# Computing the general path's flag in the last encoder layer, and branching on it ahead of the network's warm-ups and first transposes

## The chip, the cores and the metric

The kernel runs on the 8 cores of one Trainium2 chip. Each core works alone on one of the eight batches: no core waits for another. A run's time is the device time of the slowest core, in microseconds (us). The engines are named TensorE (PE; PEld is its weight load, PEldq its sequencer), VectorE (DVE), ScalarE (ACT), GpSimd (POOL) and SyncE (SP). Each has its own program; they meet through semaphores.

## What is computed

For each batch `x` of 1024 tokens with 128 features the reference does (cut):

```python
x = x + _layernorm(_L0_attn_ref(_layernorm(x), ...))     # four encoder layers
x = x + _layernorm(_L0_ffn_ref(_layernorm(x), ...))      # gated network

# one encoder layer, of L = 4
h = _layernorm(x, ln1_s, ln1_b)
q, k, v = h @ Wq + bq, h @ Wk + bk, h @ Wv + bv
x = x + (linear_attention(q, k, v) @ Wo + bo)
h = _layernorm(x, ln2_s, ln2_b)
x = x + relu(h @ W1 + b1) @ W2 + b2
# after the last layer: _layernorm(x, lnf_s, lnf_b)

# the network: weights w are -1, 0 or 1, times a scale per output
h = silu(x @ w1.T * s1) * (x @ w2.T * s2)
h = gelu(h @ h1.T * sh1)
h = gelu(h @ h2.T * sh2)
y = h @ w3.T * s3
```

## The kernel before

The 1024 tokens of a core are worked in 4 segments of 256 (`SEGS`), or 2 tiles of 512 (`TILES`). The state `xc` is held with features on the partitions. A product is made exact enough by splitting each operand into a high and a low part (`hhi` and `hlo`, `whi` and `wlo`): three matmuls for one product.

The network's weights are whole numbers for the inputs of the reference, so their low parts `flo` are zero, and the third matmul can be left out. The kernel doesn't take this on trust. Over the layers VectorE reduces each slot of `flo` to its largest absolute value (`dve_low_max`, into `lomax`), then turns the eleven values into 0 or 1 (`dve_nonzero`, L371). TensorE adds them over the partitions with a matmul with ones (`pe_flag`, L716, bank `FLAG`), and VectorE reduces the sums to one integer, `flag` (`dve_flag`, L376). TensorE's program loads the flag into a register (`value_load`, L1436) and branches (`pe.If`, L1437): `pe_network(flo)` is the general path with the third matmul, `pe_network(None)` the one without. With these inputs the flag is 0 and the second is run.

Each engine's program is written out by hand as a list of calls, and nothing reorders it. `rlo_done`, `flag_done` and the like are semaphores; `wait_ge` puts a wait ahead of the engine's next instruction. What sets the order around the change:

- In the last layer TensorE does the products with `W2`, by segments (`pe_w2_seg`), and between them `pe_final(s)` (L733), the products for the final norm of segment `s`: two with `gfin` from `xc`, and two that sum the squares in `sq`. `pe_final(3)` waits for `x_ready[3]` and `sq_done[3]`; ScalarE makes both in `act_last_state` (L420, L421).
- From those, the norms between the encoder and the network are worked on VectorE, with the roots on ScalarE or GpSimd: `dve_u`, `act_ru`, `dve_x1` (the sum with `x`, semaphore `x1_done`), `act_rx`, `dve_xn` (semaphore `xn_done`). Segments 0 and 1 go first; 2 and 3 are finished inside the network.
- `pe_xnt(s)` (L826) transposes `xn`; `act_xhi` and `dve_xlo` make its high and low parts, for which the first matmul of the network (`pe_gated`, L849) waits.
- `pe_warm_up(n)` (L534) is `n` matmuls of ones with ones, of no use but to keep TensorE busy. `KEEP_WARM` is 8. A float32 matmul stands in the trace as two records, so 8 warm-ups are 16.

Of the kernel before, what the change touches and what calls it, by code (L numbers as in the profile page):

```python
# [21 lines left out]
SPT = NT // SEG  # L22
# [51 lines left out]
def encoder_ffn(nc, x, consts, embed, wpack, vecs, brow, fpack, out):  # L74
    with ExitStack() as ctx:
# [112 lines left out]
        KEYVALUE = (3, 0, 7, 4)  # L188
        DEN, OUT, W2OUT = (3, 0, 7, 4), (6, 3, 0, 2), (0, 0, 4, 5)
        Q = (1, 5)  # L190
        KVSUM, MBANK, CONSTS, FLAG, WARM = 2, 6, 7, 4, 5

        BLOCKS = ((0, 2, 3, 1), (0, 2, 3, 1))
        FOLD_COLS = (slice(OQ, OW1), slice(OW1, OW2))
# [169 lines left out]
        def dve_low_max(slots):  # L364

            dve = nc.vector
            for k in slots:
                dve.wait_ge(flo_done, k + 1)
                dve.tensor_reduce(lomax[:, k:k + 1], flo[:, k * NT:(k + 1) * NT], AXIS.X, ALU.max, apply_absolute_value=True).then_inc(lomax_done, 1)
# [164 lines left out]
        def pe_warm_up(n):  # L534


            for _ in range(n):
                nc.tensor.matmul(bank(WARM)[:, 0:P], ones[:, :], ones[:, :], start=True, stop=True)
# [449 lines left out]
        def dve_out(s):  # L988
# [3 lines left out]
                last = dve.scalar_tensor_tensor(ob[:, xcols(c)], yt(c), ry[:, c:c + 1], xt[:, c, :], ALU.mult, ALU.add)  # L992
            last.then_inc(ob_done, 1)

        def pe_network(lo):
            pe_gated(0, lo, range(KB))
            pe_hidden1(0, lo, range(KB - 1))
            pe_xnt(2)
            pe_xnt(3)
            pe_hidden1(0, lo, range(KB - 1, KB), range(2))  # L1000
            pe_gated(1, lo, range(2))

            pe_hidden1(0, lo, range(KB - 1, KB), range(2, KB))
            pe_gated(1, lo, range(2, KB))
            pe_hidden1(1, lo, range(2), range(2))
            pe_hidden1(1, lo, range(2), range(2, KB))
            pe_hidden1(1, lo, range(2, KB))
            pe_hidden2_first(lo)
            pe_hidden2(1, lo, range(2))
            pe_down(0, lo)  # L1010
            pe_hidden2(1, lo, range(2, 3))
            pe_out_tokens(0)
            pe_out_tokens(1)
            pe_hidden2(1, lo, range(3, KB))
            pe_down(1, lo)
            pe_out_tokens(2)
            pe_out_tokens(3)

        with nc.Block() as block:
# [196 lines left out]
            @block.vector  # L1216
            def _(dve):
                dve_stats0(0)
                dve_stats0(1)
                dve_aggregate0(0)  # L1220
                dve_aggregate0(1)
                dve_stats0(2)
                dve_norm0(0)
                dve_norm0(1)
                dve_stats0(3)
                dve_aggregate0(2)
                dve_aggregate0(3)
                dve_embed(0)
                dve.wait_ge(cst_in, 16)
                dve.wait_ge(vec_in, 16)  # L1230
                folds(dve, 0)
                dve_plus(0)
                dve_embed(1)
                dve_norm0(2)
                dve_norm0(3)
                dve_fold_add(0, 0)
                for l in range(L):
                    new = f_slots(l - 1) if l >= 1 else ()
                    old = f_slots(l - 2) if l >= 2 else ()
                    if l > 0:  # L1240
                        dve_add_ffn(l - 1, 2)
                        dve_row_sums(l)
                    dve_hi(2 * l, 0)
                    if l > 0:
                        dve_hi(2 * l, 1)
                        dve_add_ffn(l - 1, 3)
                        lo(dve, 2 * l, 0)
                        if l == 1:
                            folds(dve, 3)
                            dve_plus(3)  # L1250
                        dve_low_max(old[2:3])
                    else:
                        dve_embed(2)
                        dve_embed(3)
                        dve_qkv_lo(0)
                        dve_hi(0, 1)
                    if l == 0:
                        dve_constants()
                        lo(dve, 0, 0)
                        dve_fold_add(0, 1)  # L1260
                    dve_hi(2 * l, 2)
                    dve_low_max(old[3:])
                    if l == 0:
                        dve_row_sums(0)
                    if l == 1:
                        dve_final_scales()
                    dve_hi(2 * l, 3)
                    dve_kp(l, 0)
                    full(dve, 2 * l, 3)
                    dve_kp(l, 1)  # L1270
                    lo(dve, 2 * l, 3)
                    dve_qp(l, 0)
                    if l == 0:
                        dve_plus(1)
                    dve_kp(l, 2)
                    dve_kp(l, 3)
                    dve_qp(l, 1)
                    dve_kv_masks(l)
                    if l < L - 1:
                        dve_fold_add(l + 1, 0)  # L1280
                    dve_kvt(l)
                    if l == 0:
                        folds(dve, 2)
                        dve_plus(2)
                    dve_low_max(new[:1])
                    dve_qz(l, 0)
                    dve_kvo(l)
                    dve_qz(l, 1)
                    dve_qz(l, 2)
                    dve_add_attn(l, 0)  # L1290
                    dve_add_attn(l, 1)
                    dve_qz(l, 3)
                    dve_add_attn(l, 2)
                    dve_square(2 * l + 1, 2)
                    dve_add_attn(l, 3)
                    dve_hi(2 * l + 1, 0)
                    dve_square(2 * l + 1, 3)
                    dve_hi(2 * l + 1, 1)
                    dve_hi(2 * l + 1, 2)
                    lo(dve, 2 * l + 1, 1)  # L1300
                    dve_hi(2 * l + 1, 3)
                    if l < L - 1:
                        dve_fold_add(l + 1, 1)
                    dve_low_max(new[1:] if l == L - 1 else new[1:2])
                    dve_relu_lo(l, 0)
                    dve_relu_lo(l, 1)
                    dve_add_ffn(l, 0)
                    dve_add_ffn(l, 1)
                dve_add_ffn(L - 1, 2)
                dve_nonzero()  # L1310

                for s in range(SPT):
                    dve_u(s)
                    dve_u_stats(s)
                for s in range(SPT):
                    dve_x1(s)
                    dve_x1_stats(s)
                dve_xn(0)
                dve_xn(1)
                dve_flag()  # L1320
                dve_u(2)
                dve_u(3)
                dve_xlo(0)
                dve_xlo(1)
                dve_u_stats(2)
                dve_u_stats(3)
                dve_gate(0, 0)
                dve_gate(0, 1)
                dve_x1(2)
                dve_gate(0, 2)  # L1330
                dve_x1_stats(2)
                dve_gate(0, 3)
                gate_lo(dve, 0, 2)
                dve_x1(3)
                gate_lo(dve, 0, 3)
                dve_x1_stats(3)
                dve_xn(2)
                dve_xn(3)
                dve_xlo(2)
                dve_xlo(3)  # L1340
                dve_gate(1, 0)
                dve_gate(1, 1)
                gate_lo(dve, 1, 0)
                dve_gate(1, 2)
                dve_gate(1, 3)
                gate_lo(dve, 1, 2)
                gate_lo(dve, 1, 3)
                for t in range(TILES):
                    dve_hidden_lo(t, ghi, glo, g1_done, g1lo_done)
                dve_hidden_lo(0, ahi, alo, g2_done, g2lo_done)  # L1350
                dve_hidden_lo(1, ahi, alo, g2_done, g2lo_done, range(KB - 1))
                dve_y_stats(0)
                dve_hidden_lo(1, ahi, alo, g2_done, g2lo_done, range(KB - 1, KB))
                dve_out(0)
                dve_out(1)
                dve_y_stats(1)
                dve_out(2)
                dve_out(3)

            @block.tensor  # L1360
            def _(pe):
# [12 lines left out]
                for l in range(L):  # L1374
# [46 lines left out]
                    if l < L - 1:  # L1421
                        pe_var(2 * l + 2, 0)
                        pe_var(2 * l + 2, 1)
                    if l == L - 1:
                        pe_final(0)
                        pe_final(1)
                    pe_w2_seg(l, 3, l == L - 1)
                pe_final(2)
                pe_flag()
                pe_final(3)  # L1430
                pe_warm_up(KEEP_WARM)
                pe_xnt(0)
                pe_xnt(1)
                pe.wait_ge(flag_done, 1)
                pe_warm_up(KEEP_WARM // 2)
                general = pe.value_load(flag[0:1, 0:1], min_val=0, max_val=P)  # L1436
                with pe.If(general > 0):  # L1437
                    pe_network(flo)
# [47 lines left out]
```

## Time and profile before

| | us |
|---|---|
| median of 3 runs | 207.83 |
| lowest and highest run | 207.03, 208.42 |
| span of the profiled execution (slowest core, core 3) | 207.7 |
| spans of the eight cores in it | 204.1 to 207.7 |
| TensorE busy with matmuls | 178.5 (86%) |
| VectorE busy | 159.9 (77%) |
| ScalarE busy | 129.1 (62%) |
| GpSimd busy | 89.8 (43%) |

The profile is of one execution, taken by the hardware profiler, and times in it are counted from the span's start. The encoder takes the first 140 us, the final norm of segments 0 and 1 the next 10, the network the rest. Busy shares are means over all of that; the change touches only the stretch between 136 and about 160 us. Matmuls are pipelined and the ends of their records are modelled, so the distance between two starts is a better measure of what one takes than its duration. The granted clock is that of TensorE: 1.00 is 2.4 GHz, 0.50 is 1.2 GHz.

### The profile page before, as it was taken

How to read it: one execution, taken by the hardware profiler on the slowest of the kernel's cores; microseconds unless marked ns; L12 is line 12 of the kernel's file. 1: busy time of each engine (PE TensorE's matmuls, PEld its weight loads, DVE VectorE, ACT ScalarE, POOL GpSimd, SP SyncE). 2: the span in 40 equal slices, each digit the busy share in tenths (PEclk: the TensorE clock that was granted, in tenths of full speed). 3: DMA queues.
4: the chain of work that ended last, by engine and by line, in shares of the span. 5: the costliest groups of instructions: out<-in, count | busy, mean ns of one | idle time of the engine just before them, and what ended most of it. 6: DMA issues, size and time to landing. Idle time of an engine off the chain costs nothing.

```text
span 207.7 us, 3094 instructions; the slowest of 8 cores (204.1 to 207.7 us)
## 1 busy us (share of the span) xinstructions
PE 178.5 (86%) x954; PEld 146.9 (71%) x954; DVE 159.9 (77%) x366; ACT 129.1 (62%) x308; POOL 89.8 (43%) x105
## 2 busy tenths in 40 slices
PE   8369689899788999978899959899939998999971
PEld 8149587789666789857689756689937766888850
DVE  1556969997989998889998988997956847555264
ACT  2234636687666778766677747574717258999661
POOL 8343820859825768934858931920033402000020
PEclk9856969999999999999999999999996999999999
DMA  5999204000003100000000000000000000000002
GB/s 113 256 314 326 111 3 118 35 1 3 2 0 108 43 5 0 0 2 0 3 0 0 3 0 0 2 0 5 0 6 0 3 0 0 0 3 2 0 24 77
DMA packets 2618, 8.13 MB, mean 39 GB/s; under 512 B 420, under 2 KB 932, under 8 KB 2472
## 3 DMA queue, kind: packets, MB, share of 16 engines
q1 hardware_dynamic: 2312, 7.62, 11.8%
q10 hardware_dynamic: 288, 0.28, 0.8%
q8 instruction: 10, 0.16, 0.4%
q14 instruction: 8, 0.07, 0.1%
HBM read 7.38 MB, written 0.52 MB: 38 GB/s over the span
## 4 chain that ended last, share of the span: by engine, by line
PE 48%; DVE 26%; issue 9%; ACT 9%; DMA 5%; POOL 1%; DVEq 0%; SPq 0%; ACTq 0%; POOLq 0%
PE bank L849 8%; PE bank L852 7%; DMA wall<-wpack 5%; PE bank L687 4%; PE bank L633 4%; DVE hlo L499 4%; PE bank L576 3%; DVE hhi L307 3%; PE bank L608 3%; PE bank L610 3%; PE bank L609 3%; PE bank L564 3%; ACT rstd L442 3%; PE bank L659 2%; PE bank L602 2%
## 5 line engine op out<-in xcount | busy, mean ns | idle before, releaser
L492 POOL TENSOR_TENSOR hf<-xc,rstd 127x256 f32<-127x256 f32 x28 | 25.5, 926 | 24.5 <-ACT rstd L442 24.5
L307 DVE TENSOR_TENSOR hhi<-xc,rstd 127x256 fp32r<-127x256 f32 x32 | 21.5, 682 | 2.8 <-ACT rstd L442 2.8
L510 POOL TENSOR_TENSOR wlo<-wall,whi 128x512 fp32r<-128x512 f32 (+1 forms) x11 | 13.3, 1208 | 23.9 <-ACT whi L393 23.9
L477 ACT ACTIVATE ahi<-bank 128x512 fp32r<-128x512 f32 x32 | 16.5, 605 | 7.6 <-PE bank L687 7.6
L576 PE MATMUL bank<-sq,ones 128*128 128x256 f32 x64 | 19.4, 405 | 1.5 <-DVE fold L268 1.4
L437 ACT ACTIVATE rstd<-bank 128x256 f32<-128x256 f32 x32 | 12.2, 381 | 13.1 <-PE bank L576 12.3
L356 DVE SCALAR_TENSOR_TENSOR alo<-bank,ahi 128x512 fp32r<-128x512 f32 x32 | 19.5, 675 | 0.2 <-ACT ahi L477 0.2
L849 PE MATMUL bank<-ahi,fhi 128*128 128x512 f32 x40 | 16.0, 401 | 1.5 <-DVE g L888 0.8
L499 POOL TENSOR_TENSOR hlo<-hf,hhi 127x256 fp32r<-127x256 f32 x20 | 16.0, 808 | 1.8 <-DVE hhi L307 0.8
L678 PE MATMUL bank<-hhi,whi 128*128 128x256 f32 x64 | 16.2, 290 | 0.4 <-DVE hhi L307 0.2
L408 ACT ACTIVATE sq<-xc 128x256 f32<-128x256 f32 x27 | 11.1, 418 | 8.0 <-DVE xc L362 3.7
L608 PE MATMUL bank<-ahi,whi 128*128 128x256 f32 (+1 forms) x48 | 16.1, 335 | 0.0
L852 PE MATMUL bank<-alo,fhi 128*128 128x512 f32 x40 | 15.6, 391 | 0.0
L679 PE MATMUL bank<-hhi,wlo 128*128 128x256 f32 x64 | 15.4, 278 | 0.0
L609 PE MATMUL bank<-ahi,wlo 128*128 128x256 f32 (+1 forms) x48 | 15.3, 319 | 0.0
L610 PE MATMUL bank<-alo,whi 128*128 128x256 f32 (+1 forms) x48 | 15.3, 319 | 0.0
L678 PEld LDWEIGHTS bank<-hhi,whi 128*128 128x128 f32 x64 | 12.0, 187 | 2.9 <-DVE hhi L307 1.8
L576 PEld LDWEIGHTS bank<-sq,ones 128*128 128x128 f32 x64 | 11.3, 202 | 3.7 <-ACT sq L408 2.5
L531 POOL TENSOR_TENSOR flo<-fw,fhi 128x512 fp32r<-128x512 f32 x11 | 13.9, 1285 | 0.0
L442 ACT ACTIVATE rstd<-rstd 128x256 f32<-128x256 f32 x32 | 13.3, 416 | 0.6
L938 ACT ACTIVATE g<-bank,vec 128x512 f32<-128x512 f32 x16 | 11.5, 720 | 3.3 <-PE bank L852 3.2
L849 PE MATMUL bank<-ghi,fhi 128*128 128x512 f32 x32 | 12.6, 395 | 0.0
(156 smaller groups left out, 514.4 us busy)
## 6 DMA issues: line engine op xcount, KB each, us to landing
fw<-fpack SPq DMA_DIRECT2D x1, 2816.0 KB, 18.9
wall<-wpack SPq DMA_DIRECT2D x4, 448.0 KB, 7.0
wall<-wpack SPq DMA_DIRECT2D x4, 320.0 KB, 7.4
xt<-x SPq DMA_DIRECT2D x2, 256.0 KB, 5.1
rz<-embed SPq DMA_DIRECT2D x1, 512.0 KB, 8.5
out<-ob SPq DMA_DIRECT2D x4, 128.0 KB, 1.9
cst<-consts ACTq DMA_DIRECT2D x1, 256.0 KB, 6.7
br<-brow SPq DMA_DIRECT2D x4, 3.5 KB
```

The costliest lines, as they stand in the source:

```text
L307: dve.tensor_tensor(feats(hhi)[:, seg(s)], feats(xc)[:, seg(s)], feats(rstd)[:, seg(s)], ALU.mult).then_inc(hi_done, 1)
L356: dve.scalar_tensor_tensor(alo[:, m, tile(t)], bank(4 * t + m), 0.0, ahi[:, m, tile(t)], ALU.max, ALU.subtract).then_inc(rlo_done, 1)
L442: act.activation(rstd[:, seg(s)], rstd[:, seg(s)], ACT.Exp, scale=-0.5).then_inc(rstd_done, 1)
L492: engine.tensor_tensor(feats(hf)[:, seg(s)], feats(xc)[:, seg(s)], feats(rstd)[:, seg(s)], ALU.mult).then_inc(hf_done[s], 1)
L499: engine.tensor_tensor(feats(hlo)[:, seg(s)], feats(hf)[:, seg(s)], feats(hhi)[:, seg(s)], ALU.subtract).then_inc(lo_done[s], 1)
L576: pe.matmul(bank(VAR[j % 2][s])[:, 0:SEG], ones[:, :], sq[:, seg(s)], start=True, stop=True).then_inc(var_done, 1)
L608: pe.matmul(out_ap, lhi, rhi, start=start, stop=False)
L609: pe.matmul(out_ap, llo, rhi, start=False, stop=False)
L610: return pe.matmul(out_ap, lhi, rlo, start=False, stop=stop)
L678: pe.matmul(o, whi[:, l % 2, w1_cols(m)], hhi[:, seg(s)], start=s % SPT == 0, stop=False)
L849: pe.matmul(out_ap, fhi[:, w], xh, start=start, stop=False)
L852: return pe.matmul(out_ap, fhi[:, w], xl, start=False, stop=stop)
```

## The change

- VectorE calls `dve_nonzero` in the last layer, ahead of the low parts of the hidden values (`dve_relu_lo`), and `dve_flag` as soon as segment 2's state is added, ahead of `dve_u(0)`.
- TensorE calls `pe_flag` ahead of `pe_final(0)`. The bank for its result is 7 and no longer 4.
- The eight and the four warm-ups and the two transposes `pe_xnt(0)`, `pe_xnt(1)` that stood between `pe_final(3)` and the load of the flag now stand behind the branch, in both paths, and the warm-ups are 24: 4 after each of `ru_done` 1 and 2, 8 after each of `x1_done` 1 and 2.

```diff
@@ pe_network @@
+        def pe_keep_warm():
+            pe = nc.tensor
+            for s in range(SPT):
+                pe.wait_ge(ru_done, s + 1)
+                pe_warm_up(KEEP_WARM // 2)
+            for s in range(SPT):
+                pe.wait_ge(x1_done, s + 1)
+                pe_warm_up(KEEP_WARM)
+
         def pe_network(lo):
+            pe_keep_warm()
+            pe_xnt(0)
+            pe_xnt(1)
             pe_gated(0, lo, range(KB))
@@ VectorE @@
                     dve_low_max(new[1:] if l == L - 1 else new[1:2])
+                    if l == L - 1:
+                        dve_nonzero()
                     dve_relu_lo(l, 0)
...
                 dve_add_ffn(L - 1, 2)
-                dve_nonzero()
+                dve_flag()
...
                 dve_xn(0)
                 dve_xn(1)
-                dve_flag()
                 dve_u(2)
@@ TensorE @@
                     if l == L - 1:
+                        pe_flag()
                         pe_final(0)
                         pe_final(1)
                     pe_w2_seg(l, 3, l == L - 1)
                 pe_final(2)
-                pe_flag()
                 pe_final(3)
-                pe_warm_up(KEEP_WARM)
-                pe_xnt(0)
-                pe_xnt(1)
                 pe.wait_ge(flag_done, 1)
-                pe_warm_up(KEEP_WARM // 2)
                 general = pe.value_load(flag[0:1, 0:1], min_val=0, max_val=P)
                 with pe.If(general > 0):
```

Where the last products of the final norm end and the flag is loaded, TensorE's order before was this (each row is a matmul or several alike, with the tiles that it writes and reads; in brackets the semaphores that it waits for):

```order
546 L740 MATMUL bank<-gfin,xc 128x128 [waits x_ready3]
547 L740 MATMUL bank<-gfin,xc 128x128
548 L743 MATMUL bank<-ones,sq 128x2 [waits sq_done3]
549 L743 MATMUL bank<-ones,sq 128x2
550 L538 MATMUL bank<-ones 128x128 x8
551 L833 MATMUL bank<-cst,xn 128x128 [waits xn_done]
552 L833 MATMUL bank<-cst,xn 128x128
553 L833 MATMUL bank<-cst,xn 128x128 [waits xn_done]
554 L833 MATMUL bank<-cst,xn 128x128
555 L538 MATMUL bank<-ones 128x128 [waits flag_done]
556 L538 MATMUL bank<-ones 128x128 x3
557 L1436 TENSOR_LOAD flag
```

The wait for `flag_done` is on the warm-up of row 555, and the load has none. In the changed kernel the same place reads:

```order
548 L743 MATMUL bank<-ones,sq 128x2 [waits sq_done3]
549 L743 MATMUL bank<-ones,sq 128x2
550 L1446 TENSOR_LOAD flag [waits flag_done]
551 L1446 ISA x2
552 L1447 COMPARE_AND_BRANCH
553 L538 MATMUL bank<-ones 128x128 [waits ru_done]
554 L538 MATMUL bank<-ones 128x128 x3
555 L538 MATMUL bank<-ones 128x128 [waits ru_done]
556 L538 MATMUL bank<-ones 128x128 x3
557 L538 MATMUL bank<-ones 128x128 [waits x1_done]
558 L538 MATMUL bank<-ones 128x128 x7
559 L538 MATMUL bank<-ones 128x128 [waits x1_done]
```

The load now waits for the flag itself and stands directly behind `pe_final(3)`; the warm-ups are behind the branch, and the transposes of `xn` behind the last of them.

On VectorE, at the end of the last layer (`alo` is the low part of the hidden values, `u` the first value of the final norm), the difference is this:

```order
 L369 TENSOR_REDUCE lomax<-flo 128x1 x2
-L356 SCALAR_TENSOR_TENSOR alo<-bank,ahi 128x512 x8
-L362 SCALAR_TENSOR_TENSOR xc<-bank,cent,xc 128x256 x3
 L374 TENSOR_SCALAR lomax<-lomax 128x11
+L356 SCALAR_TENSOR_TENSOR alo<-bank,ahi 128x512 x8
+L362 SCALAR_TENSOR_TENSOR xc<-bank,cent,xc 128x256 x3
+L379 TENSOR_REDUCE flag<-bank 1x1
 L797 SCALAR_TENSOR_TENSOR u<-bank,rf,bfin 128x128 x2
```

The comparison with zero has moved ahead of the eight `alo`, and the flag's reduction to the end of the layer.

## Rows read from the trace of the kernel before

**Rows 1.** Comparison of the cores: span and mean granted TensorE clock of each.

```profile
core 1: 204.2 us, clock 0.982
core 2: 205.0 us, clock 0.982
core 3: 207.7 us, clock 0.958
```

**Rows 2.** Chain of waits, core 3, 150 to 155 us: start, us, what.

```profile
150.17 1.03 DVE u L797 x4
...
151.96 2.77 issue
```

**Rows 3.** Timeline, TensorE, core 3: start us, us, line, out<-in, records [idle before].

```profile
146.62 0.37 PE L720 MATMUL bank<-lomax,ones 128*128 128x11 f32 x2
146.85 0.69 PE L740 MATMUL bank<-gfin,xc 128*128 128x128 f32 x4
...
147.74 2.03 PE L538 MATMUL bank<-ones 128*128 128x128 f32 x16
149.61 0.38 PE L833 MATMUL bank<-cst,xn 128*128 128x128 f32 x2
150.16 0.44 PE L833 MATMUL bank<-cst,xn 128*128 128x128 f32 x2 [0.17 <-DVE xn L819]
150.43 1.06 PE L538 MATMUL bank<-ones 128*128 128x128 f32 x8
154.73 0.50 PE L849 MATMUL bank<-hhi,fhi 128*128 128x512 f32 x1 [3.25 <-issue]
```

**Rows 4.** Load and branch in TensorE's queue, core 3: min/median/max ns, first and last start.

```profile
L1436 PEldq TENSOR_LOAD <-flag x1: 488/488/488, 150.2 to 150.2; - x1
...
L1437 PEldq COMPARE_BRANCH  x1: 3576/3576/3576, 151.1 to 151.1; - x1
```

**Rows 5.** DMA queues, core 3, 152 to 152.25 us: packets, MB, share of 16 engines.

```profile
q8 instruction: 1, 0.02, 28.9%
```

**Rows 6.** Timeline, VectorE, core 3.

```profile
142.41 0.48 DVE L362 SCALAR_TENSOR_TENSOR xc<-bank,cent,xc 128x256 f32<-128x256 f32 x1 [0.54 <-PE bank L610]
...
150.02 0.15 DVE L379 TENSOR_REDUCE flag<-bank 1x1 int32<-1x11 f32 x1
```

**Rows 7.** Timeline, ScalarE, core 3.

```profile
146.39 0.47 ACT L421 ACTIVATE sq<-bank,cent 128x256 f32<-128x256 f32 x1
```

**Rows 8.** Timeline, TensorE, core 3, where the last segment's transposes meet the network.

```profile
166.59 0.44 PE L833 MATMUL bank<-cst,xn 128*128 128x128 f32 x2 [0.46 <-DVE xn L819]
...
167.96 0.50 PE L849 MATMUL bank<-hhi,fhi 128*128 128x512 f32 x1
```

**Rows 9.** Windows, core 3: length, busy us of five engines, PEclk, DMA share, GB/s.

```profile
155.00:156.00 1.00, 1.00 (x6) 0.79 (x6) 0.00 (x0) 0.04 (x1) 0.00 (x0) 1.00 0.09 16
156.00:157.00 1.00, 1.00 (x4) 0.81 (x3) 0.32 (x1) 0.65 (x1) 0.00 (x0) 0.51 0.00 0
...
160.00:161.00 1.00, 1.00 (x6) 0.70 (x5) 1.00 (x3) 0.99 (x2) 0.59 (x2) 1.00 0.00 0
```

**Rows 10.** Windows, 150 to 160 us: core 1, then core 7, last of eight.

```profile
core 1: us, PE busy (x) PEld busy (x) DVE busy (x) ACT busy (x) POOL busy (x), PEclk, DMA share, GB/s
150.00:160.00 10.00, 8.28 (x34) 6.21 (x35) 7.02 (x13) 4.84 (x8) 4.36 (x7) 1.00 0.01 3
...
core 7: us, PE busy (x) PEld busy (x) DVE busy (x) ACT busy (x) POOL busy (x), PEclk, DMA share, GB/s
150.00:160.00 10.00, 7.65 (x25) 5.85 (x26) 5.55 (x16) 4.31 (x7) 4.75 (x8) 0.83 0.02 3
```

**Rows 11.** Timeline, TensorE, core 3, the warm-ups at the kernel's start.

```profile
0.98 5.03 PE L538 MATMUL bank<-ones 128*128 128x128 f32 x22 [0.98 <-POOL ones L1056]
```

**Rows 12.** Timeline, TensorE: the network's first matmul on core 1, then on core 2.

```profile
150.81 0.50 PE L849 MATMUL bank<-hhi,fhi 128*128 128x512 f32 x1 [3.00 <-issue]
151.48 0.50 PE L849 MATMUL bank<-hhi,fhi 128*128 128x512 f32 x1 [3.37 <-issue]
```

More of the change, by code:

```diff
@@ L190, in encoder_ffn @@
         Q = (1, 5)
-        KVSUM, MBANK, CONSTS, FLAG, WARM = 2, 6, 7, 4, 5
+        KVSUM, MBANK, CONSTS, FLAG, WARM = 2, 6, 7, 7, 5
         BLOCKS = ((0, 2, 3, 1), (0, 2, 3, 1))
```

## The prediction, made before the changed kernel ran

> **What bounds the kernel now.** I read the comparison of the cores first [rows 1]: core 3 is the slowest, its span is 207.7 us, and the median of the three timed runs is 207.83 us, so a sum made on core 3 can be put against the median as it stands. Then the chain of work that ended last around the place of the change [rows 2]: VectorE writes the last of `hlo` until 151.96, and then 2.77 us go to nothing but "issue" before the first matmul of the feed-forward network starts at 154.73. The timeline of TensorE shows the same from its side [rows 3]: final products until about 147.7, eight warm-up matmuls (16 records), the transposes `pe_xnt(0)` and `pe_xnt(1)` as their inputs come, four more warm-ups, and then an idle time of 3.25 us.
>
> The queue rows say what this idle time is [rows 4]. The load of the flag starts at 150.2 and takes 0.49 us; the branch starts at 151.1 and lasts 3.58 us, to 154.7. One packet of 0.02 MB on an instruction queue moves inside it, at about 152 [rows 5]: the target of the branch was not there and had to be fetched. From the load's start to the first matmul behind the branch it is 154.73 - 150.2 = 4.53 us.
>
> What did the load wait for? It has no wait of its own before the change; the wait for `flag_done` is on the warm-up matmul ahead of it. VectorE's flag reduction starts at 150.02 and the chain leaves it at 150.17 [rows 2, 6]; the load starts at 150.2, while the warm-ups ahead of it start only at 150.43 [rows 3]. So TensorE's sequencer runs ahead of the matmuls' execution, but it did not run past the last unfulfilled wait ahead of the load. This is the reading on which the forecast rests.
>
> **The change part by part.**
>
> *VectorE.* `dve_nonzero` goes in front of the `alo` work, `dve_flag` behind `dve_add_ffn(L - 1, 2)`. That last addition starts at 142.41 and takes 0.48 us [rows 6], the flag's reduction 0.15 us [rows 6], so the flag is ready at about 143.05 instead of 150.17. VectorE then waits for `rf` anyway, which covers the reduction: 0.
>
> *TensorE ahead of the load.* The flag's matmul moves from behind `pe_final(2)` to in front of `pe_final(0)`. It takes 146.85 - 146.62 = 0.23 us [rows 3]. Everything between is 0.23 us later, what is behind is not: the end of TensorE's work ahead of the load stays at 147.74.
>
> *The load.* It still stands behind `pe_final(3)`, whose last two products wait for `sq_done[3]`. ScalarE makes that square from 146.39 to 146.86 [rows 7], and 0.23 us later after the change, as it waits for a matmul behind the moved one: 147.1. If the load cannot pass a wait, it starts at 147.1, and the first instruction behind the branch at 147.1 + 4.53 = 151.63. The flag's being ready at 143.05 is worth nothing there. Gained against before: 154.73 - 151.63 = 3.1 us.
>
> *Behind the branch.* This is what costs. Before, TensorE did `pe_xnt(0)` and `pe_xnt(1)` ahead of the branch, so that `hhi` and `hlo` were made in its shadow. Now `pe_network` begins with `pe_keep_warm`: 4 + 4 + 8 + 8 = 24 warm-ups, and the two transposes stand behind them. The warm-ups' waits (`ru_done` 1 and 2, `x1_done` 1 and 2) are all met by 149, because the work that meets them feeds the `xn` which the transpose at 150.16 took in [rows 3]. So they run back to back. Eight warm-ups took 149.61 - 147.74 = 1.87 us [rows 3], 0.234 us each; 24 take 5.61 us. The transposes: 150.43 - 150.16 = 0.27 us for one pair [rows 3]. From the second pair's start to the matmul that needs its `hlo` the nearest rows are those of `pe_xnt(3)`: 167.96 - 166.59 = 1.37 us [rows 8]. The first matmul of the network thus starts at 151.63 + 5.61 + 0.27 + 1.37 = 158.88, against 154.73: 4.15 us later. The activation table's load stays covered.
>
> *The clock.* The idle time that ends at 154.73 is followed, from 156 on, by a granted clock of 0.51 (1.2 GHz); at 160 it is 1.00 (2.4 GHz) again [rows 9]. Over 150 to 160 us the clock is 0.83 on six cores and 1.00 on cores 1 and 2 [rows 10]: this fall comes on most cores, not on all. After the change TensorE idles from 147.74 to 151.63, 3.9 us, rather more than the 3.25 us of before; so I expect the fall on most cores again, but now over the warm-ups. What the warm-up matmuls cost at 1.2 GHz is shown at the kernel's start, 22 records in 5.03 us, 0.23 us a record [rows 11], against 1.87 / 16 = 0.117 at 2.4 GHz. The mean of 0.83 over 10 us is 1.7 us lost in speed, and that is what I take: 1.7 us more, if it falls.
>
> *The tail.* Cores 1 and 2, which kept the clock through this stage, ran from the network's first matmul to the end of their span in 204.2 - 150.81 = 53.4 us and 205.0 - 151.48 = 53.5 us [rows 1, 12]; core 3 with its slow gated products took 207.7 - 154.73 = 53.0 us. The slow clock there cost nothing at the end, so its going away gives nothing back. For a network in full clock I take 53.45 us, 0.5 us more than core 3 has now.
>
> *Sum.* 158.88 + 53.45 = 212.3 us without a fall of the clock, and 212.3 + 1.7 = 214.0 us with it: 4.6 or 6.3 us over the 207.7 of before. As most cores showed the fall, the second is the likelier, and I forecast 213.8 us, 2.9% more.
>
> Bounds of the unknown terms: the idle time at the branch was 3.00 us on core 1 and 3.37 us on core 2 [rows 12], 3.25 on core 3: -0.25 to +0.1 us. The clock's part: 0 to 1.7 us, or 2.0 with a fall that lasts somewhat longer. The tail: 53.0 to 53.5 us. Together 211.6 to 214.5.
>
> **Rivals.**
>
> *The load runs ahead of the waits (not slower).* If the sequencer takes up the load before the queued products' waits are met, the load starts as soon as the flag is there, 143.05, and the branch has ended (143.05 + 4.53 = 147.58) when TensorE comes to the end of `pe_final(3)`, at 147.74. No idle time is left, and none for the clock to fall in. The network's first matmul is at 147.74 + 5.61 + 0.27 + 1.37 = 154.99, and the end at 154.99 + 53.45 = 208.4 us, +0.4%: the same. It holds in full for a load that starts by 143.2; for each us later the time is one us more, so up to a start at 144.6 it stays within 1% (209.9 us). For it speaks that the load did start ahead of the warm-ups of before; against it that in this trace it sat behind a wait of a matmul ahead of it, to 0.03 us. The Trainium skill, "Advanced Engine Details and Errata", sections "Sequencer Loop" and "Engine Queue Depths", bears on this: engine instructions wait in a queue, 64 deep for TensorE, while control instructions are started by the sequencer. By that rule alone the load would not have waited for the warm-up's semaphore, which it did. I give this rival 0.12.
>
> *The branch is short.* If the 3.58 us were the queue's draining and not the fetch, a branch with little queued behind it would end soon after its start at 148.0. The time would again be near the 208.4 us, or up to 209. Against it: the warm-ups ended at 150.43 + 1.06 = 151.49, only 0.4 us into the branch, and the packet moved after them [rows 3 to 5]. The skill's same page, section "Control Flow Timing", puts a compare-and-branch at about 108 ns; the row here has 3.58 us, and the measurement decides. By the page's price the sum would be 208.4 us. Chance 0.03.
>
> *No fall of the clock.* 212.3 us, as above. Cores 1 and 2 speak for it, six cores against; the slowest core decides, and it need not be one that fell. Chance 0.25.
>
> *Faster.* It would need the network's first matmul more than 2 us earlier than now. But all 24 warm-ups stand behind `pe_final(3)` in TensorE's order, and 154.99 is the floor even with a free branch. Only a cheaper tail could do it; none is seen. Chance 0.02.
>
> **How the numbers follow.** Forecast with the fall 0.58, without it 0.25, the two that end near 208.4 together 0.15, faster 0.02. Leaving the last two out, the range is 211.2 to 214.9 us: the bounds above and 0.4 us more, as three runs of before already differ by 1.4 us. Under 1% a comparison of two medians of this kernel tells nothing from no change. 1% is 2.1 us, so both first cases are slower; the third is "same", with a little of it beyond. Slower 0.85, same 0.13, faster 0.02.
>
> **What would show it.** In the changed kernel's trace: the load at the end of the square of segment 3, near 147 on a core that runs like core 3, not at the flag (143); a branch of 3.3 to 3.8 us with an instruction packet in it; 48 warm-up records without a wait between, some of them twice as long; transposes some 8 us later than before; VectorE and ScalarE idle meanwhile; no low clock in the gated products. The forecast fails if the load starts at the flag, if the branch is much shorter, or if the warm-ups' waits are met only after the branch and the warm-ups so lie beside other work.

## The result, and the profile after

| | before | after |
|---|---|---|
| median of the runs, us | 208.11 (207.03 to 208.42) | 214.35 (213.77 to 214.52) |
| span of the slowest core in the profile, us | 207.7 (core 3) | 212.5 (core 2) |

The changed kernel takes 1.0299 times the time of the kernel before, 95% interval 1.0267 to 1.033: 3.0% slower. The forecast was 213.8 us.

The device time is not the slowest core's span alone. The profiled execution after has a time of 214.32 us and a longest span of 212.5 us; in the runs of either kernel of which both are at hand the difference is 1.74 to 1.92 us. The profiled execution of before, 207.7 us of span, thus stands for about 209.5 us, an estimate, 1.4 us over the median. The prediction took span and median for the same; what that did to it is told below.

Comparison of the cores of the changed kernel (span and mean granted clock), against [rows 1]:

```profile
core 1: 210.5 us, clock 0.967
core 2: 212.5 us, clock 0.959
core 3: 209.1 us, clock 0.967
```

It is another core that comes last. On core 2 the stretch of the change reads as follows. First ScalarE's square of segment 3 (timeline; [rows 7] before), then the load and the branch in TensorE's queue ([rows 4] before):

```profile
144.79 0.47 ACT L421 ACTIVATE sq<-bank,cent 128x256 f32<-128x256 f32 x1
```

```profile
L379 DVE TENSOR_REDUCE flag<-bank x1: 146/146/146, 141.0 to 141.0; 1x1 int32<-1x11 f32 x1
L1446 PEldq TENSOR_LOAD <-flag x1: 491/491/491, 145.3 to 145.3; - x1
...
L1447 PEldq COMPARE_BRANCH  x1: 3687/3687/3687, 146.2 to 146.2; - x1
```

The flag is there at 141.2, but the load starts at 145.3, with the end of the square at 145.26. On all eight cores it starts 0.06 us after that square. The branch takes 3.69 us. A packet on the instruction queue moves inside it, as before ([rows 5]; 146.2 to 149.9 us: queue, packets, MB, share of 16 engines):

```profile
q8 instruction: 1, 0.02, 2.0%
```

Timeline of TensorE, core 2, against [rows 3, 12]:

```profile
145.03 0.69 PE L740 MATMUL bank<-gfin,xc 128*128 128x128 f32 x4
145.55 0.51 PE L743 MATMUL bank<-ones,sq 128*128 128x2 f32 x4
149.92 7.69 PE L538 MATMUL bank<-ones 128*128 128x128 f32 x48 [3.86 <-issue]
157.45 0.60 PE L833 MATMUL bank<-cst,xn 128*128 128x128 f32 x4
159.09 0.50 PE L849 MATMUL bank<-hhi,fhi 128*128 128x512 f32 x1 [1.05 <-DVE hlo L844]
```

The idle time of the branch is 3.86 us, then 48 warm-up records run without a gap for 7.5 us, and only then come the transposes; the network's first matmul is 1.64 us behind the first of these. The chain of waits of the same stretch (start, us, what; against [rows 2]) has nothing in it but this:

```profile
146.06 3.86 issue
149.92 7.69 PE bank L538 x48
157.61 0.23 PE bank L833 x2
...
157.87 0.39 ACT hhi L839
...
158.28 0.77 DVE hlo L844 x2
```

VectorE has no instruction from 149.5 to 158.28: its `hlo` is marked with an idle time of 8.77 us.

Windows of core 2 (the column behind the five engines is PEclk), against [rows 9]:

```profile
146.00:147.00 1.00, 0.06 (x1) 0.00 (x0) 0.97 (x5) 0.67 (x4) 0.00 (x0) 1.00 0.00 0
147.00:148.00 1.00, 0.00 (x0) 0.00 (x0) 0.94 (x6) 0.55 (x3) 0.00 (x0) 0.73 0.07 16
148.00:149.00 1.00, 0.00 (x0) 0.00 (x0) 1.00 (x5) 1.00 (x1) 0.00 (x0) 0.50 0.00 0
...
153.00:154.00 1.00, 1.00 (x7) 1.00 (x6) 0.00 (x0) 0.00 (x0) 0.00 (x0) 0.50 0.00 0
154.00:155.00 1.00, 1.00 (x10) 1.00 (x10) 0.00 (x0) 0.00 (x0) 0.00 (x0) 0.86 0.00 0
```

On this core the clock falls to 1.2 GHz while TensorE still idles and stays there over the first four us of the warm-ups. It is not so on every core. On core 3 (timeline, then a window) the warm-ups have begun when it falls, it is back at 1.00 from 151 on, and the 48 records take 7.1 us:

```profile
146.65 7.25 PE L538 MATMUL bank<-ones 128*128 128x128 f32 x48 [3.50 <-issue]
```

```profile
147.00:148.00 1.00, 1.00 (x9) 1.00 (x8) 0.00 (x0) 0.00 (x0) 0.00 (x0) 0.73 0.07 16
```

### The profile page after: what moved, and what is told of

Same layout as the page of the kernel before. It is cut to its first block, busy times and chain, and to the rows that moved or that the text cites. A ratio compares the mean times of both kernels' runs of the same rounds, so it can differ in the third digit from the quotient of the medians.

```text
span 212.5 us, 3142 instructions; the slowest of 8 cores (209.1 to 212.5 us)
## 1 busy us (share of the span) xinstructions
PE 179.4 (84%) x978; PEld 148.0 (70%) x978; DVE 161.4 (76%) x366; ACT 128.8 (61%) x308; POOL 89.8 (42%) x105
## 4 chain that ended last, share of the span: by engine, by line
PE 52%; DVE 23%; issue 9%; ACT 8%; DMA 5%; POOL 1%; DVEq 0%; SPq 0%; ACTq 0%; POOLq 0%
PE bank L849 7%; PE bank L852 7%; DMA wall<-wpack 5%; PE bank L687 4%; DVE hlo L499 4%; DVE hhi L307 4%; PE bank L538 4%; PE bank L633 3%; PE bank L576 3%; PE bank L610 3%; PE bank L608 3%; PE bank L609 3%; ACT rstd L442 3%; DVE kbc L329 2%; PE bank L659 2%
## 5 line engine op out<-in xcount | busy, mean ns | idle before, releaser
L538 PE MATMUL bank<-ones 128*128 128x128 f32 x70 | 11.9, 349 | 4.8 <-issue 3.9
L538 PEld LDWEIGHTS bank<-ones 128*128 128x128 f32 x70 | 11.5, 262 | 4.9 <-issue 3.9
```

## The experiments

The square of segment 3 is a good zero for this stretch, since what precedes it varies from core to core by up to 4.4 us and has, but for the 0.23 us of the flag's matmul, nothing to do with the change. The table gives, as the median over the eight cores of each run's profile, the time from the end of that square to the start of the load and to the network's first matmul, and from there to the end of the span (the tail). The ratio is that of the time to the kernel before, with its 95% interval.

| kernel | to the load | to the network | tail | ratio |
|---|---|---|---|---|
| before | 3.38 | 7.92 | 53.4 | 1 |
| changed | 0.06 | 13.72 | 53.4 | 1.0299 (1.0267 to 1.033) |
| flag_early_only | 3.32 | 7.80 | 53.4 | 1.0002 (0.9972 to 1.0031) |
| no_warm_behind | 0.06 | 6.36 | 54.1 | 0.9977 (0.9946 to 1.0009) |
| warm_12 | 0.06 | 10.80 | 53.4 | 1.0157 (1.0098 to 1.0217) |
| xnt_first | 0.06 | 12.00 | 53.4 | 1.0204 (1.0126 to 1.0281) |
| load_mid | -2.15 | 9.77 | 53.4 | 1.0085 (1.0049 to 1.0121) |
| load_mid_no_warm | -2.16 | 7.48 | 55.1 | 1.0057 (1.0016 to 1.0097) |
| warm_ahead | 2.33 | 8.73 | 54.9 | 1.0124 (1.0087 to 1.0162) |
| inv_after | 0.06 | 8.17 | 53.5, three cores 55.2 to 55.5 | 1.0079 (1.0042 to 1.0117) |
| inv_before | 3.38 | 5.15 | 53.5, three cores 55.5 to 55.6 | 0.9945 (0.9913 to 0.9977) |
| no_branch | none | 5.14 | 53.4 | 0.9858 (0.9825 to 0.9891) |
| inv_short_general | 3.38 | 5.14 | 53.4 | 0.9874 (0.9804 to 0.9943) |
| two_parts | 3.38 | 5.15 | 53.4 | 0.9837 (0.9799 to 0.9875) |

The theory: the load waits for what stands ahead of it, the branch is a far jump that costs the fetch of its target, and the 24 warm-ups lie bare behind it, in part at the slow clock. The rivals: the load runs ahead of the waits; the branch's time is the draining of the queue; the warm-ups lie beside other work.

**The early flag alone.**

```diff
+                pe_flag()              # as in the changed kernel; dve_nonzero, dve_flag too
                 pe_final(0)
...
                 pe_final(3)
                 pe_warm_up(KEEP_WARM)
                 pe_xnt(0)
                 pe_xnt(1)
                 pe.wait_ge(flag_done, 1)
                 pe_warm_up(KEEP_WARM // 2)
```

> The flag is computed early as in the changed kernel, but TensorE's warm-ups, transposes, load and branch stand where they stood before. Theory: the load waits for the second xn, which is ready only 0.07 us before the flag was, so it starts at the same time relative to it and the time is that of before, 208.1 within 0.5 us. Rival (the flag's late computation is what delays the load): the load starts with the first warm-ups and the time falls by 2 us.

Ratio 1.0002, and the load starts 3.32 us after the square instead of 3.38, as expected of a load that waits for the second `xn`. The flag's early computation is worth nothing by itself. Its cost of 0.23 us on TensorE is less than the interval can show.

**The warm-ups behind the branch taken away, halved, and put behind the transposes.**

```diff
 # no_warm_behind
         def pe_network(lo):
-            pe_keep_warm()
             pe_xnt(0)
 # warm_12
-                pe_warm_up(KEEP_WARM // 2)
+                pe_warm_up(KEEP_WARM // 4)
-                pe_warm_up(KEEP_WARM)
+                pe_warm_up(KEEP_WARM // 2)
 # xnt_first
-            pe_keep_warm()
             pe_xnt(0)
             pe_xnt(1)
+            pe_keep_warm()
```

> The changed kernel without the 24 warm-ups behind the branch; the transposes follow the branch directly. Theory (the loss is the warm-ups in front of the transposes, at the clock of the moment): 24 x 0.234 = 5.6 us go, and up to 2 us of slow clock on them, so 214.35 - 7.5 = about 207, between 206.3 and 208.7; the network's first matmul 1.7 us behind the first transpose. The clock may now fall over the gated products instead, at little cost. Rival (the loss is the late branch, and the warm-ups lie beside something else): time stays above 211. Load and branch as in the changed kernel in both.

> The changed kernel with 12 warm-ups behind the branch in place of 24 (2 + 2 + 4 + 4). Load, branch, idle time and the fall of the clock stay as they are. Theory: the slow clock lasts as long as with 24, so it is the warm-ups at 2.4 GHz that go: 12 x 0.234 = 2.8 us, 211.5 us, and the 12 left take 4.4 to 5.6 us. Rival (a warm-up costs the same mean of 0.32 us each): 3.9 us less, 210.5 us.

> The changed kernel with the two transposes ahead of the 24 warm-ups behind the branch. Theory (the warm-ups cost their own time, at the clock of the moment, wherever they stand between the branch and the first gated product): only the 1.1 us in which hhi and hlo are made are now covered, 13.7 - 1.1 = 12.6 us from the square of segment 3 to the network, and 214.35 - 1.1 = 213.2 us. Rival (it is the transposes' delay that costs, not the warm-ups): 208 to 210 us.

Without them the time is 207.88 us, 0.9977 of before: the whole loss of the changed kernel goes with them, the slow clock that lay over them included. The network starts 13.72 - 6.36 = 7.4 us sooner, the time falls by 6.5, as 0.6 us is lost again in the tail, whose products now run at the slow clock. With 12 of them it is 211.39 us (211.5 expected): the half that went took 2.9 us, 0.24 us each, the price at 2.4 GHz, and the half that stayed holds all of the slow clock. The timeline of TensorE on core 4 of that kernel:

```profile
148.99 5.18 PE L538 MATMUL bank<-ones 128*128 128x128 f32 x24 [3.59 <-issue]
154.01 0.60 PE L833 MATMUL bank<-cst,xn 128*128 128x128 f32 x4
```

24 records in 5.0 us, 0.21 us a record, against 0.157 in the changed kernel (7.53 us for 48). With the transposes first it is 212.98 us (213.2 expected), 1.4 us better than the changed kernel and far from the rival's 208 to 210: it is the warm-ups themselves that cost, little their standing in front of the transposes. The network starts 1.7 us sooner, where 1.1 was expected. In the changed kernel the warm-ups lie beside nothing.

**The load between the final products of segments 2 and 3.**

```diff
         def pe_network(lo):
-            pe_keep_warm()
+            pe_final(3)
+            pe_warm_up(KEEP_WARM)            # load_mid only
             pe_xnt(0)
             pe_xnt(1)
+            pe_warm_up(KEEP_WARM // 2)       # load_mid only
...
                 pe_final(2)
-                pe_final(3)
                 pe.wait_ge(flag_done, 1)
```

> The flag early as in the changed kernel, but load and branch stand between the final products of segments 2 and 3, and segment 3's products, 8 warm-ups, the two transposes and 4 warm-ups stand behind the branch, in the order of the kernel before. Theory 1 (the load starts when the waits of what stands ahead of it are met): it starts at the end of ScalarE's square of segment 2, some 2.4 us before the first of segment 2's final products runs, and the branch has ended about 1.3 us after the last of them; the network's first matmul is no longer held up by the branch, the stretch of 2.8 us is gone: 205.6 us, 1.2% under the kernel before. Theory 2 (the load starts when the matmuls ahead have shrunk to a few records): it starts as segment 2's final products run, the branch ends 3 us later, and the time is within 1 us of the kernel before, 207 to 209.

Measured 210.02 us: both theories missed. The flag's rows and TensorE's timeline on core 7 show why:

```profile
L1447 PEldq TENSOR_LOAD <-flag x1: 490/490/490, 143.7 to 143.7; - x1
```

```profile
143.71 0.28 PE L610 MATMUL bank<-alo,whi 128*128 128x256 f32 x1
...
144.73 0.28 PE L610 MATMUL bank<-alo,whi 128*128 128x256 f32 x1
144.85 0.60 PE L740 MATMUL bank<-gfin,xc 128*128 128x128 f32 x4
145.29 0.51 PE L743 MATMUL bank<-ones,sq 128*128 128x2 f32 x4
148.40 1.22 PE L740 MATMUL bank<-gfin,xc 128*128 128x128 f32 x4 [2.60 <-issue]
149.41 0.85 PE L743 MATMUL bank<-ones,sq 128*128 128x2 f32 x4
150.12 3.76 PE L538 MATMUL bank<-ones 128*128 128x128 f32 x16
```

The flag is reduced at 141.6, and the last wait ahead of the load is met at 142.17, when ScalarE's square of segment 2 ends on that core (141.75 and 0.42 us). Yet the load starts only at 143.7, when ten records of `pe_w2_seg`, the first of them just begun, and the eight of `pe_final(2)` are not done. On every core of this run 17 matmul records and 16 weight loads have not begun at that moment: 33 instructions. What stands ahead of a load seems to have a bound, and the first theory had none. The branch then left 2.6 us of idle time, the clock fell (0.50 from 148 to 154), and `pe_final(3)` and the eight warm-ups (3.6 us, for 1.9 at 2.4 GHz) ran slowly in front of the transposes.

> As the run with the load between the final products of segments 2 and 3, without the 8 and 4 warm-ups behind the branch. There the 8 warm-ups ran at 1.2 GHz in front of the first transpose, 3.6 us, while its xn had long been ready. Theory: the load starts as there, with 34 to 36 instructions ahead; the transposes follow segment 3's final products at once, and the network starts about 4 us earlier than there: 210.0 - 3.5 = 206.5 us, with the slow clock now over part of the network. Rival (the warm-ups lay beside the norms' work and cost nothing): 210 us.

Measured 209.13 us, 2.6 us over what I expected. The network starts 2.3 us sooner than in load_mid, not 4, as its transposes soon wait for `xn`, and the tail is 1.7 us longer. Timeline of VectorE, core 3:

```profile
155.24 0.75 DVE L888 SCALAR_TENSOR_TENSOR g<-bank,vec,sg 128x512 f32<-128x512 f32 x1 [1.56 <-ACT sg L881]
156.95 0.75 DVE L888 SCALAR_TENSOR_TENSOR g<-bank,vec,sg 128x512 f32<-128x512 f32 x1 [0.96 <-ACT sg L881]
```

The first two results `g` of its gated products come 1.71 us apart at the slow clock. On core 1 of before, at the full clock, they come at 152.76 and 153.69, 0.93 us apart.

**The bound of the queue, tested.**

```diff
         def pe_network(lo):
-            pe_keep_warm()
             pe_xnt(0)
...
                 pe_final(3)
+                pe_warm_up(2 * KEEP_WARM)
                 pe.wait_ge(flag_done, 1)
```

> The changed kernel with 16 warm-ups ahead of the load and none behind the branch. The 16 warm-ups (64 instructions) are queued behind the last wait, which is met at the end of the square of segment 3. Theory 1 (only waits ahead hold the load up): the load starts at that square's end, the branch is over when the warm-ups are, no idle time, no slow clock: 206.9 us. Theory 2, from the run with the load between segments 2 and 3, where the load started with some 34 to 36 instructions still ahead of it although all their waits were met 1.5 us earlier (the queue holds only so many): the load starts when 8 or 9 of the 16 warm-ups are left, 2.3 us after the square, the branch ends 2 to 2.5 us after the last warm-up and the time is about 209 us.

The load starts 2.33 us after the square; 2.3 was expected of the bound, 0 of the waits alone. On core 5:

```profile
L1446 PEldq TENSOR_LOAD <-flag x1: 487/487/487, 147.2 to 147.2; - x1
```

```profile
145.54 3.82 PE L538 MATMUL bank<-ones 128*128 128x128 f32 x32
151.99 0.66 PE L833 MATMUL bank<-cst,xn 128*128 128x128 f32 x4 [2.64 <-issue]
```

At 147.2, (147.2 - 145.54) / 0.117 = 14 record times have passed, and 15 of the 32 records have begun: 17 are left, and 16 weight loads, on every core, as before. The load comes 1.6 us behind the last met wait in load_mid and 2.3 us in this kernel, so it is no fixed delay. Whether the number left decides or the time that they take, records of nearly the same length can't tell; the last kernel of this section does. The Trainium skill, "Advanced Engine Details and Errata", section "Engine Queue Depths", gives TensorE a queue of 64; ahead of a load these two kernels show 33 instructions not yet begun. The time, 210.44 us, is 1.4 over the 209 expected, which is what the tail is longer (54.9 us for 53.4): here too the slow clock lay over the gated products.

**The two paths exchanged: is it the fetch?**

```diff
-                with pe.If(general > 0):
-                    pe_network(flo)
-                with pe.Else():
-                    pe_network(None)
+                with pe.If(general < 1):
+                    pe_network(None)
+                with pe.Else():
+                    pe_network(flo)
```

> The changed kernel with the two paths exchanged: the branch tests for flag < 1 and the short path stands directly behind it, so that it is not jumped over. Theory 1 (the 3.3 to 3.9 us of the branch are the fetch of a far target): the branch falls to a few tenths of a us, the warm-ups start at the end of segment 3's final products, no idle time and no fall of the clock, so 3.5 + 2 us less: about 208.8 us. Theory 2 (the branch waits for TensorE's queue to drain, or costs this much by itself): the branch stays at 3.3 us or more and the time at 214.

> The kernel before with the two paths exchanged (test for flag < 1, short path directly behind the branch), nothing else. Theory (the branch costs what the fetch of a far target costs; not taken it is 0.085 us, as the exchanged form of the changed kernel showed): the load still starts with the flag, the branch ends 1 us later, before the second hlo is written, and the network's first matmul follows hlo at once instead of 2.8 us later; no idle time for the clock to fall in: 208.1 - 2.8 + 0.4 = 205.7 us, between 205.0 and 206.5. Rival (something else between hlo and the network takes the time, or the far jump at the program's end now costs it): 207 or more.

The branch rows of inv_after, core 2, and the timeline of TensorE there:

```profile
L1447 PEldq COMPARE_BRANCH  x2: 85/1946/3808, 148.1 to 203.3; - x2
```

```profile
147.49 0.51 PE L743 MATMUL bank<-ones,sq 128*128 128x2 f32 x4
148.27 5.62 PE L538 MATMUL bank<-ones 128*128 128x128 f32 x48 [0.27 <-issue]
153.72 0.60 PE L833 MATMUL bank<-cst,xn 128*128 128x128 f32 x4
```

The branch at 148.1 takes 0.085 us where it took 3.69. The idle time is 0.27 us, the clock stays at 1.00, and the 48 records take 5.45 us, 0.227 us for each warm-up. From the square to the network it is 8.17 us, 5.55 less than in the changed kernel: the price of the far target and of the slow clock behind it. The time is 210.33 us, 1.5 more than the 208.8 expected, as three cores have a tail 2 us longer. And 8.17 is still more than the 7.92 of before, so the bare warm-ups eat all that a free branch gives. The draining of the queue is out as well: in the changed kernel TensorE's work ended at 146.06 and the branch went on to 149.9.

But a second row of the branch's line, at 203.3, takes 3.81 us: at the end of the short path TensorE now jumps over the general one. The Trainium skill, "Runtime: NRT & Kernel Launch", section "Instruction fetch mechanics", says that instructions are fetched in blocks of 16 KB in sequence, and that a branch taken to a block that is not there must wait for its fetch; the runs agree, with one packet of 0.02 MB inside each far branch, which takes 3.2 to 4.1 us over all runs, and 0.085 us for one not taken. In inv_before the network starts 5.14 to 5.16 us after the square on every core, 2.8 us sooner, yet the time is 207.04 us and not 205.7: three of the eight cores have a tail of 55.5 to 55.6 us. The output transfers of core 2, which has such a tail, and of core 3, which has not:

```profile
DMA to landing us min/median/max: 1.9/2.0/4.1
DMA to landing us min/median/max: 1.8/1.9/1.9
```

On core 2 it is the last transfer, issued at 202.7, that takes 4.1 us to land. It is so on all six cores with a long tail, three here and three of inv_after (3.6 to 4.1 us, against 1.8 to 1.9 on the other ten).

**The whole branch left out, and a near end.**

```diff
 # no_branch
-                general = pe.value_load(flag[0:1, 0:1], min_val=0, max_val=P)
-                with pe.If(general > 0):
-                    pe_network(flo)
-                with pe.Else():
-                    pe_network(None)
+                pe_network(None)
 # inv_short_general, on inv_before
                 with pe.Else():
-                    pe_network(flo)
+                    pe_gated(0, flo, range(KB))
```

> The kernel before without the load of the flag and without the branch and the general path; the rest, the flag's computation too, stays. The general path for weights that are not exact is left out. It prices the whole of load and branch. Theory: the first matmul follows hlo, as with the exchanged paths; 205.7 us, and within 0.5 us of that kernel. If it is clearly faster than that one, the far jump at the end or the load itself still cost something there.

> The kernel with exchanged paths, and of the general path only the gated products of the first tile are left, a twelfth of it or so; the rest of the general path is left out (it is not run with these weights). Theory (with the paths exchanged the cost has moved to the end: TensorE's program jumps over the general path there, 3.5 to 3.8 us, fetches the next block, and on 2 or 3 of 8 cores ends 2 us after the output is stored): with a short path to jump over, no far fetch, all cores have the tail of 53.4 us from the network's first matmul to the span's end, and the time is that of the kernel without a branch, 205.0 us within 0.6. Rival (the long tails of 55.5 us have another cause): some cores keep them, and the time is near 207.

no_branch leaves out the load, the branch and the general path. Its time is 204.96 us (205.7 was expected): together they cost the kernel before 1.4%. With little to jump over the two branches take 0.08 and 0.18 us, on core 2:

```profile
L1437 PEldq COMPARE_BRANCH  x2: 80/130/180, 148.8 to 197.7; - x2
```

All eight tails are 53.4 to 53.5 us, and the time is 205.75 us, at the far end of the 205.0 within 0.6 that was expected (0.9874, an interval that holds no_branch's ratio). The long tails of inv_before go when the far jump at the end goes. There the core did not end 2 us behind a stored output, as the expectation has it: the output itself landed late, at 206.8 of 207.2 us on core 2. Which cores have them goes with the length of that jump: 3.36 to 3.62 us on the six with a long tail in inv_before and inv_after, 3.73 to 4.11 us on the ten without. How a shorter jump lengthens the last output transfer was not tried.

**A version that beats both.** If the program must jump far, the jump should be put where its time is covered: behind some 17 long records whose waits have been met.

```diff
             pe_hidden2(1, lo, range(2))
+
+        def pe_network_end(lo):
             pe_down(0, lo)
...
-                with pe.If(general > 0):
+                with pe.If(general < 1):
+                    pe_network(None)
+                with pe.Else():
                     pe_network(flo)
+                with pe.If(general < 1):
+                    pe_network_end(None)
                 with pe.Else():
-                    pe_network(None)
+                    pe_network_end(flo)
```

> A version meant to beat both: the kernel before with the exchanged paths, and the network cut in two parts, each with its own test of the same register and both paths: the first part ends behind the second hidden products of blocks 0 and 1 of tile 1, the second is the rest (some 150 instructions in the general path). The whole computation is kept. Theory from the runs: the first branch is not taken and costs 0.1 us; the far jump over the general path's first part comes where all waits ahead are met (the last glo some 4 us before), so it starts with about 36 instructions, 18 matmuls of 0.233 us = 4.2 us, still queued, and its 3.5 to 3.8 us are hidden; the jump at the end is near and takes under 0.2 us. All cores have the tail of 53.4 to 53.6 us, 205.1 us, ratio 0.986 to the kernel before. Rival (a jump always starts late enough, or the next block comes late enough, to leave a gap): an idle time of 1 to 4 us on TensorE in front of the down products of tile 0, 206 to 209 us.

204.88 us, ratio 0.9837 (0.9799 to 0.9875), with the whole computation kept and the flag where it was before. The branch rows of core 6:

```profile
L1439 PEldq COMPARE_BRANCH  x2: 88/1736/3383, 149.0 to 183.6; - x2
L1443 PEldq COMPARE_BRANCH  x2: 83/192/302, 187.2 to 197.9; - x2
```

and TensorE over the end of the far jump, which lasts from 183.6 to 187.0:

```profile
187.06 0.39 PE L852 MATMUL bank<-glo,fhi 128*128 128x512 f32 x1
187.29 0.39 PE L849 MATMUL bank<-ghi,fhi 128*128 128x512 f32 x1
187.51 0.39 PE L852 MATMUL bank<-glo,fhi 128*128 128x512 f32 x1
187.74 0.40 PE L849 MATMUL bank<-ahi,fhi 128*128 128x512 f32 x1
```

No gap: the first product behind the jump (`ahi`, at 187.74) follows the last one ahead of it by 0.23 us. When the jump starts at 183.6, 17 matmul records and 17 weight loads ahead of it have not begun, on every core. These records take 0.23 us each and not 0.117, and the number is the same: the bound of the load holds for a jump too, and matmuls run all through it.

## Why the prediction came out

- **The load sits behind the square of segment 3.** Right: forecast 147.1 on a core like core 3, at the end of the shifted square; measured 0.06 us behind it on all cores, with the flag 4 us old. The rival in which the load runs ahead of the waits has fallen. But the reading that the last unfulfilled wait holds the load was half of it: 33 instructions not yet begun hold it too, which load_mid and warm_ahead showed and the prediction did not have.
- **4.53 us from the load to the first instruction behind the branch.** 149.92 - 145.3 = 4.6 us.
- **24 bare warm-ups.** 5.61 us at the full clock, measured 5.45 in inv_after; with 1.7 us for the slow clock 7.3, measured 7.53 on core 2. The clock fell on all eight cores. On cores 0, 3, 4 and 7 the warm-ups take 7.0 to 7.1 us, 1.6 over 5.45: the term of 1.7 us. On cores 1, 2, 5 and 6 the fall came earlier, in the idle time, and the slow stretch lasted twice as long (147.5 to 154.3 on core 2, 147.5 to 150.9 on core 3); the warm-ups take 7.5 to 8.3 us, so there the term was 0.4 to 1.1 us short.
- **Transposes to the network, 0.27 + 1.37 = 1.64 us.** Measured 1.64.
- **The tail of 53.45 us.** Measured 53.4 to 53.7. But the sentence under it, that the slow clock over the gated products "cost nothing at the end", was wrong, and in the trace of before already. It was read from core 3, where the clock fell 1.3 us behind the network's first matmul. On core 0 of before the clock is at 0.50 with that matmul (its row below; the span is 206.7 us), and on core 5 it falls 0.6 us behind it; their tails are 54.8 and 54.6 us. In no_warm_behind, warm_ahead and load_mid_no_warm, where the slow clock lay over the network's start, the tail grew by 0.6 to 1.7 us.

```profile
151.87 0.79 PE L849 MATMUL bank<-hhi,fhi 128*128 128x512 f32 x1 [3.16 <-issue]
```

- **The step that failed: "a sum made on core 3 can be put against the median as it stands".** The time is the slowest span and 1.8 us, and core 3 of before reached the square at 146.86, a late one (the sum had it at 147.1 after the change; core 2 of the changed kernel, its slowest, has it at 145.26, 1.8 us earlier). The sum for the span was 214.0 us, 1.5 more than the 212.5 measured; with the 1.8 us that belong on top it would have forecast 215.8 us, outside its own range. The two errors nearly cancelled, and the 213.8 us against 214.35 is closer than the steps deserve. Counted as a difference they come nearer: 13.7 - 7.9 = 5.8 us more to the network at the median core, 6.2 us in the time; the prediction had 158.88 + 1.7 - 154.73 = 5.85 to the network, and 0.5 in the tail. The 0.5 us belong to core 3 alone; the median tail is 53.4 us before and after.
- **The sum of the short branch.** By the prediction's own rows a branch of 0.1 us would start at 148.0 and end at 148.1, 0.4 us behind TensorE's work, so that rival's sum is 208.8 us and not 208.4. A branch of 3.69 us rules it out either way.

## What to carry to other kernels

A taken branch over a long path took 3.2 to 4.1 us here; one with a near target took 0.18 to 0.30 us, and one that fell through 0.09 us. Don't move what hid it (here two transposes and the making of `hhi` and `hlo`) behind it: put the likely path directly behind the test, and let the far jump start where 17 long matmuls, all their waits met, are still queued. A warm-up matmul on the path costs its full time, 0.23 us here and twice that at the slow clock. The 24 of the changed kernel kept 0.6 us out of the tail and put 7.4 us in front of the network. Make a forecast as a difference from a common zero near the change, and look up what the reported time holds beside the span.

## What was not expected of the hardware

- In four kernels a load or a jump of TensorE's started only when 17 matmul records ahead of it had not begun, although all of their waits were met: 17, with 16 weight loads, ahead of the load in load_mid, load_mid_no_warm and warm_ahead, and 17, with 17 weight loads, ahead of the far jump of two_parts, on all eight cores of each.
- In load_mid an idle time of 2.6 us on core 7 brought the clock down, while 2.5 us on core 4 of the same run and 3.0 and 3.4 us on cores 1 and 2 of before [rows 10, 12] did not: the length of the gap alone did not tell whether it falls.
- The same far jump that costs 3.5 to 3.8 us on all cores at the program's end in inv_before lengthened the span by 2 us on three cores and by nothing on five. The three have the shortest jumps, and their last output transfer takes 2 us longer to land; the cause stays open.
